# Graph attention over 8192 nodes: adjacency entries loaded in pairs of row tiles, the first pair without the wait for the transposes

### What is the reference?

```python
# x: (8192, 128) f32, adj: (8192, 8192) int32, a: (256, 1) f32
h = maximum(layernorm(x), 0)
x_tan = arctanh(norm) * h / norm            # norm: clipped length of a row of h
wh1, wh2 = x_tan @ a[:128], x_tan @ a[128:]
e = leaky_relu(wh1 + wh2.T, 0.2)            # 8192 x 8192
scores = where(adj > 0, e, -9e15)
x_tan_prime = softmax(scores, axis=1) @ x_tan
out = x + proj(expmap0(x_tan_prime))
```

### What was edited?

A quarter's four transfers of one row tile each become two transfers of two row tiles each, with one semaphore for each transfer. The first transfer waits for the mask matmuls of the quarter that held the slots, and for the scaling of its offsets into `sc` instead of their transposes. The second transfer waits for those transposes as well. Whoever waits for an item of entries now waits for its pair.

```diff
-        adj_in = [sem(f"adj_in{i}") for i in range(QRING * R)]
+        adj_in = [sem(f"adj_in{i}") for i in range(QRING * R // 2)]
...
         def wait_entries(engine, item):
+
             q = item // R
-            engine.wait_ge(adj_in[item % (QRING * R)], 16 * (q // QRING + 1))
+            engine.wait_ge(adj_in[item // 2 % (QRING * R // 2)], 16 * (q // QRING + 1))
...
                 if q >= QRING:
                     pool.wait_ge(masked, d_upto((q - QRING + 1) * SQ))
                     pool.wait_ge(summed, a_upto((q - QRING + 1) * SQ))
-
-                    pool.wait_ge(mt_in[(q - QRING + 1) % 2], 16 * ((q - QRING + 1) // 2 + 1))
-                for r in range(R):
-                    G.dma_start(mask_at(q, r), adj[b * BLK + r * P:b * BLK + (r + 1) * P, k * QW:(k + 1) * QW]
-                                ).then_inc(adj_in[(q * R + r) % (QRING * R)], 16)
+                    pool.wait_ge(scaled, q - QRING + 1)
+                for r in range(0, R, 2):
+                    if r > 0 and q >= QRING:
+
+                        pool.wait_ge(mt_in[(q - QRING + 1) % 2], 16 * ((q - QRING + 1) // 2 + 1))
+                    G.dma_start(mask_at(q, r, 2).rearrange("p (r c) -> p r c", c=QW),
+                                adj[b * BLK + r * P:b * BLK + (r + 2) * P, k * QW:(k + 1) * QW
+                                    ].rearrange("(r p) c -> p r c", p=P)
+                                ).then_inc(adj_in[(q * R + r) // 2 % (QRING * R // 2)], 16)
```

### What did one profiled run look like?

One profiled execution on the slowest core, in us unless ns is written; L12 is line 12 of the kernel. 1 busy time (PEld: TensorE's weight loads), 2 busy tenths in 40 slices (PEclk: granted clock), 3 DMA queues, 4 the chain that ended last, 5 costly groups with the idle time before them and its releaser, 6 DMA issues.

```text
span 1234.1 us, 30638 instructions
## 1 busy us (share of the span) xinstructions
PE 1190.6 (96%) x11669; PEld 1174.0 (95%) x11669; DVE 1124.3 (91%) x1842; ACT 1130.0 (92%) x2036; POOL 305.3 (25%) x495
## 2 busy tenths in 40 slices
PE   6878999999999999999999999999999999999996
PEld 6878999999999999999999999999999999999996
DVE  7799999998999999999989899999999999998523
ACT  7698999998999999999989999999999989999995
POOL 3200104222142314214131322314232421413010
PEclk9999999999999999999999999999999999999998
DMA  9954888888979898788989889897989878886321
GB/s 231 213 119 87 142 159 158 165 167 153 175 150 162 150 176 175 144 162 159 165 150 175 155 159 161 159 176 152 166 149 178 167 143 167 157 173 123 52 45 26
DMA packets 198034, 186.55 MB, mean 151 GB/s; under 512 B 138432, under 2 KB 163072, under 8 KB 197888
## 3 DMA queue, kind: packets, MB, share of 16 engines
q0 software_dynamic: 44784, 138.17, 59.3%
q1 hardware_dynamic: 153104, 46.44, 21.2%
HBM read 281.02 MB, written 4.23 MB: 231 GB/s over the span
## 4 chain that ended last, share of the span: by engine, by line
PE 76%; DVE 9%; issue 7%; POOL 4%; ACT 2%; DMA 2%; SPq 0%; DVEq 0%; ACTq 0%; POOLq 0%
PE acc L948 61%; PE mb L933 12%; DVE junk L636 2%; PE acc L887 2%; DVE sc L646 2%; DMA mt<-sc 1%; DVE t_sb L709 1%; DVE s_sb L546 1%; POOL s_sb L369 1%; ACT p_sb L444 1%; POOL fs L379 1%; PE mb L881 1%; POOL fs L378 1%; ACT mb L431 1%; POOL fs L380 1%
## 5 line engine op out<-in xcount | busy, mean ns | idle before, releaser
L948 PE MATMUL acc<-v,p_sb 128*128 128x129 f32 x8192 | 1026.2, 278 | 2.1 <-ACT p_sb L444 1.0
L948 PEld LDWEIGHTS acc<-v,p_sb 128*128 128x128 f32 x8192 | 954.9, 192 | 4.0 <-issue 2.5
L636 DVE CUSTOM_DVE_ANT_0 junk<-s_sb,brow 128x2048 bf16<-128x2048 bf16 x248 | 568.6, 2293 | 0.0
L444 ACT ACTIVATE p_sb<-mb,pbias 128x512 f32<-128x512 f32 x640 | 428.1, 677 | 20.9 <-PE mb L933 18.4
L431 ACT ACTIVATE mb<-a8row,rbias 128x512 f32<-128x512 f32 x640 | 435.7, 681 | 0.0
L444 ACT ACTIVATE p_sb<-t_sb,bias 128x512 f32<-128x512 f32 x384 | 276.1, 719 | 51.8 <-DVE t_sb L709 45.3
L369 POOL DMA_DIRECT2D s_sb<-in_adj_dram x256 | 157.1, 636 | 672.2 <-PE mb L933 376.9
L933 PE MATMUL mb<-diag,s_sb 128*128 128x128 bf16 x3072 | 255.3, 219 | 9.9 <-ACT p_sb L444 4.8
L933 PEld LDWEIGHTS mb<-diag,s_sb 128*128 128x128 bf16 x3072 | 212.9, 98 | 20.8 <-ACT p_sb L444 9.8
L709 DVE SCALAR_TENSOR_TENSOR t_sb<-a8row,nb,mt 128x512 f32<-128x512 f32 x256 | 192.8, 754 | 7.2 <-ACT p_sb L444 7.1
L546 DVE TENSOR_SCALAR s_sb<-s_sb 128x4096 bf16<-128x4096 bf16 x124 | 153.5, 1239 | 0.6 <-DMA s_sb<-in_adj_dram 0.6
(11 more groups left out here) (119 smaller groups left out, 380.1 us busy)
## 6 DMA issues: line engine op xcount, KB each, us to landing
s_sb<-in_adj_dram POOLq DMA_DIRECT2D x256, 512.0 KB, 8.8
v<-in_x_dram SPq DMA_DIRECT2D x8, 512.0 KB, 7.2
a8row<-a_rows_dram SPq DMA_DIRECT2D x16, 256.0 KB, 3.5
ob<-in_x_dram POOLq DMA_DIRECT2D x15, 256.0 KB, 5.6
out_dram<-ob SPq DMA_DIRECT2D x15, 256.0 KB, 2.5
mt<-sc SPq DMA_TRANSPOSE x64, 4.8
xb<-in_x_dram SPq DMA_DIRECT2D x1, 256.0 KB, 3.3
out_dram<-ob SPq DMA_DIRECT2D x2, 128.0 KB, 1.8
```

The lines of the kernel that those rows point to most:

```text
L444: nc.scalar.activation(p_sb[:, g % 4, :], source, ACT.Exp, bias=offset).then_inc(exp_ok, 1)
L636: V.tensor_tensor_reduce(product, mask_at(item // R, r), brow[:, k * QW:(k + 1) * QW], 1.0, -1.0, ALU.mult, ALU.max, pm[:, r, k:k + 1]).th ...
L948: last = T.matmul(acc[:, c:c + DV], p_sb[:, g % 4, r * P:(r + 1) * P], v[:, col_of(g), :], start=(j == 0 and r % 2 == 0), stop=True, skip_ ...
```

### How fast was the old version?

| | |
|---|---|
| time, median of 3 | 1232.87 us (1232.54 to 1234.51) |
| the profiled execution's own time | 1235.94 us |
| its span | 1234.1 us |
| TensorE matmul busy | 1190.6 us, 96% |
| VectorE busy | 1124.3 us, 91% |
| ScalarE busy | 1130.0 us, 92% |
| GpSimd busy | 305.3 us, 25% |
| loads of entries | 256 of 512 KB, median 8.8 us from issue to landing |
| DMA engines, queue of the entries | 59.3% of 16 engines' span |
| granted TensorE clock, mean | 0.997 |

### What happened to the run time?

Run time went down by 0.68%.

The changed kernel takes 1225.04 us (median of 4 runs, 1224.73 to 1226.95), against 1233.69 us (median of 4, 1232.54 to 1236.91) of the kernel before, timed beside it. The ratio is 0.9932, with a 95% interval of 0.9917 to 0.9947: 8.7 us faster, and outside the range of the prediction. Runs over 1.5% above the fastest of the same kernel count as slow and are left out of the ratios.

The account below looks back on a forecast made before the run. TensorE was taken to bound the kernel from 160 to 1200 us; 0 to 1 us of its waits removed and 0 to 1 us added by shared DMA engines gave 1233.0 us, range 1229.5 to 1238.0 us.

Parts of the forecast that it names:

- the most to be won is some 6 us of idle TensorE: Steady part behind the first 100 us: TensorE's waits total 6.8 us, so an earlier transfer can give some 6 us at most.
- the whole sum: Whole kernel: 0 to 1 us of TensorE's waits removed, 0 to 1 us added where transposes share DMA engines with a load.
- TensorE doesn't wait for the root: Block's finish: an earlier root shrinks VectorE's 36.7 us wait (14 places) a little, but TensorE doesn't wait for that now.
- the 32 loads which the mask matmuls release: Loads waiting last for mask matmuls: nothing moves; in 25 others the first two row tiles may start about 5 us earlier.
- the second pair starts as before: In the 25 loads that wait last for transposes, the last two row tiles start as before, with no gain.
- Fewer issues: GpSimd's queue: four issues of 0.56 us become two larger ones; if they end sooner, the root behind starts sooner.
- transposes could suffer from sharing the DMA engines: Where a transpose shares the DMA engines with a load, 0 to 1 us is added; transposes land in 4.8 us, at most 7.6.
- The prediction's way to a slower kernel: After a block's last quarter, transposes 4 us longer could cost 0.5 us at each of 15 borders: 1240 us; slower chance 0.26.
- The 661.28 us of the prediction: Time given for the end of the transposes after a block's last quarter, with their first user a few us behind.
- Entries were never the point: Waits for entries: none by TensorE, only one by VectorE, 0.6 us.

### Why was the prediction wrong?

The main cause, outright: the change gains 8.7 us (1233.69 to 1225.04) chiefly because GpSimd starts its root earlier. The root (the square root in a block's finish, 14 small operations on GpSimd) stands behind the third load of the block in GpSimd's order, and VectorE waits for it in the middle of its scores: 36.7 us in 14 blocks before, 21.0 us after. In these blocks VectorE was 95.5% busy; of the 3.2 us that it idled in each, 2.6 us were this wait, so it had hardly any slack to win the time back before ScalarE and TensorE needed the next score. Each block lost 0.85 us (70.48 us a block before, 69.63 after, over 14 blocks). Three runs show it. With the old loads and waits and VectorE asking for the root one slot later, behind the last score of the quarter, the kernel took 1228.04 us, 5.2 us less than the kernel before timed beside it, and its median block 69.63 us. With the new loads and waits and the root delayed by five operations of 0.28 us, it took 1241.87 us. With the new waits alone, four transfers, it took 1225.38 us, and the wait for the root fell to 22.4 us. So 5.2 of the 8.7 us come back with the root's wait alone; the other 3 us are read from traces only, and stand below.

Point by point:

- **That the most to be won is some 6 us of idle TensorE was wrong, and it capped the whole sum, which took away 0 to 1 us.** It was read from busy matmuls (199.20 of 200 us) and from TensorE's listed waits (6.8 us). Matmul ends in this trace are modelled and run into the stalls. The weight loads show them: 17.0 us idle between 160 and 1150 us before, 5.8 us after, and 2003 matmuls in 200 us before against 2025 after. The Trainium skill, page "Perfetto Trace Analysis", section "Identifying the Most-Contended Engine", says to judge TensorE's headroom by its share of the peak arithmetic or by the busy share of its weight loads, and not by matmul busy time. The trace agrees on the weight loads: 196.93 and 195.19 of 200 us before, 198.83 and 198.85 after.

- **That TensorE doesn't wait for the root was wrong; this is the step that failed first, and it put at nothing the term that brought the gain.** The prediction saw the 36.7 us and even named the path, that a load which ends sooner lets the root start sooner. It dropped the term because no wait of TensorE named GpSimd. But a score of VectorE and an exponential of ScalarE stand between the root and TensorE. The exponentials' wait for VectorE's scores, 38.7 us between 160 and 1150 us before and 5.7 after, was the one to follow. What a late root costs is seen at the score that VectorE makes next, the last of the block's third quarter. Where it starts 13.25 us into the quarter, the quarter takes 17.41 us, TensorE's own pace; where it starts at 14.20 us (pairs with the old waits), 17.92 us; at 14.77 us (before), 18.39 us; at 15.07 us (changed kernel with the root delayed), 18.82 us.

- **That nothing moves in the 32 loads which the mask matmuls release was wrong, and so was that the second pair starts as before.** A load waits for several semaphores, and the trace named the wrong one as last. In six of the eight blocks where it named the mask matmuls for the load ahead of the root, that load still started 0.56 us after the transposes had landed, as in the blocks where it named the transposes. In the changed kernel it went out 2.0 us earlier in the median (-1.39 instead of 0.60 us from the quarter's first exponential), and earlier in all 14 blocks. Its second transfer, which still waits for the transposes, went out at -0.68 us, where the third of the four went out at 1.65 us before, since the transposes themselves landed at -1.32 us instead of 0.04. With it the root started at 0.05 us instead of 3.38 (medians of 11 blocks).

- **Fewer issues were the smaller part.** Two issues of 0.71 us replace four of about 0.56. Alone, with the old waits, they gave 1229.85 us, 3.2 us of gain. The two parts, 3.2 us for the issues and 7.7 us for the new waits alone, add up to more than the 8.7 us of both, as they must if TensorE sets the pace once a block takes 69.63 us.

- **That transposes could suffer from sharing the DMA engines was right in kind, but it cost nothing in the changed kernel.** The prediction's way to a slower kernel was that the transposes at each block border, sharing the DMA engines with a load, land 4 us later. There they did land later, 6.7 us after their issue in the median of 14 blocks instead of 4.8, and at 7.6 us at most, but TensorE waited nowhere for it. The other three transposes of a block landed sooner, 4.3 us instead of 4.8, and every load ended 0.9 to 2.1 us earlier in its block. (The 661.28 us of the prediction is the start of the next load; the transposes had landed at 660.72.) Where only one load in four got the new waits, transposes fell together with the old load's tail and the new load's first half: 15.6 us once in the profiled execution, in a block of 78.0 us, and even without the two longest runs the times spread from 1225.12 to 1241.58 us. Late transposes are also the likely source of the 3 us that separate 1228.04 us, with only the root's wait eased, from the changed kernel: with the old waits two blocks took 71.0 and 72.6 us behind transposes that landed late. That part of the gain is read from traces; no run was made for it alone, and it is not shown.

- **Entries were never the point, which was right.** VectorE waited 0.6 us for them before and not at all after.

### What carries over to other kernels?

When an engine's in-order queue mixes transfers that wait long with small operations that others wait for, what a transfer's wait costs is read behind it in that queue, and not from who uses the data. Before calling a matmul-bound stage full, compare weight loads and instruction counts over equal stretches, and follow every wait of VectorE or GpSimd upstream until it meets slack. A wait for several semaphores is settled by landings: see by how much each one came before the start, in several places.

### What did the runs show of the hardware?

A root operation on GpSimd (128x4 elements) took 0.20 us while VectorE was idle and 2.12 us beside a row maximum (a VectorE instruction over 128x2048 mask entries and as many of `brow`). In the changed kernel's block 8, GpSimd and then VectorE:

```profile
693.30 2.12 POOL L383 TENSOR_TENSOR fs<-fs 128x4 f32<-128x4 f32 x1
695.51 0.59 POOL L384 TENSOR_TENSOR fs<-fs 128x4 f32<-128x4 f32 x1
696.18 2.12 POOL L385 TENSOR_TENSOR fs<-con,fs 128x4 f32<-128x4 f32 x1
...
699.06 0.20 POOL L383 TENSOR_TENSOR fs<-fs 128x4 f32<-128x4 f32 x1
...
693.09 2.28 DVE L641 CUSTOM_DVE_ANT_0 junk<-s_sb,brow 128x2048 bf16<-128x2048 bf16 x1
...
695.97 2.28 DVE L641 CUSTOM_DVE_ANT_0 junk<-s_sb,brow 128x2048 bf16<-128x2048 bf16 x1
```

Each operation that meets a row maximum ends just behind it (695.42 against 695.37, 698.30 against 698.25), so few of the root's operations get through beside the row maxima, and the rest follow when VectorE has run out of work, one every 0.28 us. That is why an earlier start of 3.3 us (3.38 to 0.05 us, medians) bought only 1.1 us of VectorE's wait in the mean block. In block 8 nine of the 14 operations were done when VectorE ran dry instead of three, and its wait was 1.48 us instead of 3.13. The Trainium skill, page "SBUF — State Buffer", section "Who interferes with whom", says that a VectorE instruction with two SBUF inputs contends with a GpSimd instruction that reads SBUF, through a shared read interface. The row maximum has two SBUF inputs (`s_sb` and `brow`), and the trace agrees: the same operation takes 2.12 us beside it and 0.20 us alone.

The issue of a 1 MB transfer on GpSimd took 0.71 us and that of a 512 KB one 0.56 us (medians), so by these two sizes most of it, some 0.4 us (an estimate: 2 x 0.558 - 0.713), is paid per instruction.
